# A clipped add of the selective scan moved from VectorE to ScalarE, and eight layer-norm loads issued during the scan

### Which function is being tuned?

```python
# layer 0
xn = layernorm(x)
xp = xn @ W_xproj.T                                    # 64 + 16 + 16 columns
delta = softplus(xp[..., :64] @ W_dt.T + b_dt)
B, C = xp[..., 64:80], xp[..., 80:]
A = -exp(A_log)                                        # 1024 x 16
h[t] = h[t-1] * exp(delta[t] * A) + xn[t] * delta[t] * B[t]     # the scan
y[t] = sum_n h[t] * C[t]
x = x + y + xn * D + complex_linear(xn)
# layer 1
xn = layernorm(x)                                      # the second layer norm
x = x + attention(xn) + fp4_ffn(xn)
```

### What was edited?

The bound min(z + b, 88) becomes 88 - relu(88 - b - z). ScalarE reads the projection z from PSUM with a relu (scale -1, bias 88 - b), at step 10 of the unit before, and the exponential that follows is taken with scale -1 and bias 88. VectorE's instruction at step 8 is gone; once, at the start of the scan, VectorE computes the column 88 - b. Of the second layer norm's loads the first eight, which read the rows of the scan's first half, are issued by SyncE's queue during unit 13's turn in the scan's own list of transfers; their slots lie where the first half's diagonal tiles were.

```diff
+    ("w_b88", 128, 9, F32, 12096),
@@ scan_sync
     for u in range(9, 16):
         x2_piece(P, sp, u)
+        if u == 13:
+            sp.wait_ge(P.sem("sc_dBx"), 128)
+            for i in range(8):
+                xc_load(P, sp, i)
+def xc_load(P, sp, i):
+    sp.dma_start(out=slot(P.t["xc"], i % 8, DM),
+                 in_=P.d["x2_scr"][i * 128:(i + 1) * 128, :]).then_inc(P.sem(f"xc_in{i % 8}"), 16)
+def scan_pre(P, act, u):
+    dc = u % 8
+    if u == 0:
+        act.wait_ge(P.sem("b88_in"), 1)
+    act.wait_ge(P.sem("dt_mm"), u + 1)
+    if u >= 2:
+        act.wait_ge(P.sem("sc_zt"), u - 1)
+    act.activation(P.t["dz_s"][:], P.bank(6, 2), Act.Relu, bias=P.t["w_b88"][:, dc:dc + 1],
+                   scale=-1.0).then_inc(P.sem("dt_pre"), 1)
+    act.drain()
@@ scan_delta
-    act.wait_ge(P.sem("dt_pre"), u + 1)
-    act.activation(P.t["dz_s"][:], P.t["dz_s"][:], Act.Exp)
+    act.activation(P.t["dz_s"][:], P.t["dz_s"][:], Act.Exp, bias=P.t["w_b88"][:, 8:9], scale=-1.0)
@@ scan_scalar
+    scan_pre(P, act, 0)
     scan_delta(P, act, 0)
...
+        if n == 10 and u < 15:
+            scan_pre(P, act, u + 1)
@@ scan_pre on VectorE
-    dve.wait_ge(P.sem("dt_mm"), u + 1)
-    if u >= 2:
-        dve.wait_ge(P.sem("sc_zt"), u - 1)
-    dve.tensor_scalar(P.t["dz_s"][:], P.bank(6, 2), P.t["w_bdt"][:, dc:dc + 1], 88.0,
-                      Alu.add, Alu.min).then_inc(P.sem("dt_pre"), 1)
@@ scan_vector
-    scan_pre(P, dve, 0)
+    dve.memset(t["w_b88"][:, 8:9], 88.0)
+    dve.tensor_scalar(t["w_b88"][:, 0:8], t["w_bdt"][:], -1.0, 88.0, Alu.mult, Alu.add).then_inc(P.sem("b88_in"), 1)
...
-        if n == 8 and u < 15:
-            scan_pre(P, dve, u + 1)
@@ lnc_sync
-    for i in range(NT):
-        if i >= 8:
-            sp.wait_ge(P.sem("lnc_normed"), i - 7)
-        sp.dma_start(out=slot(P.t["xc"], i % 8, DM),
-                     in_=P.d["x2_scr"][i * 128:(i + 1) * 128, :]).then_inc(P.sem(f"xc_in{i % 8}"), 16)
+    for i in range(8, NT):
+        sp.wait_ge(P.sem("lnc_normed"), i - 7)
+        xc_load(P, sp, i)
```

More of the change, by code:

```diff
@@ L129 @@
     ("c_ls", 128, 4, F32, 11680), ("rp_sc", 128, 4, F32, 11712), ("bn6", 128, 24, F32, 11776),
-    ("nmr", 128, 16, F32, 11872), ("mh", 64, 8, F32, 11936), ("dneg", 64, 64, BF16, 11968),
+    ("nmr", 128, 16, F32, 11872), ("mh", 64, 8, F32, 11936), ("dneg", 64, 64, BF16, 11968), ("w_b88", 128, 9, F32, 12096),
     ("xnT", 128, 8 * T, BF16, 12 * K), ("xpb", 96, T, BF16, 84 * K),
@@ L638, in scan_carry @@
              ).then_inc(P.sem("sc_carry"), 1)
-def scan_pre(P, dve, u):
-    dc = u % 8
-    dve.wait_ge(P.sem("dt_mm"), u + 1)
-    if u >= 2:
-        dve.wait_ge(P.sem("sc_zt"), u - 1)
-    dve.tensor_scalar(P.t["dz_s"][:], P.bank(6, 2), P.t["w_bdt"][:, dc:dc + 1], 88.0,
-                      Alu.add, Alu.min).then_inc(P.sem("dt_pre"), 1)
 def scan_u(P, dve, u):
```

### What does the profiler show before the change?

The page is one execution under the profiler, slowest core; times in us unless marked ns, Lnnn a source line. Parts: engine busy times, 40 slices in busy tenths (PEclk is TensorE's granted clock), DMA queues, the critical chain, the costliest instruction groups (busy, mean ns, idle before and its releaser), DMA issues.

```text
span 2219.3 us, 31277 instructions; the slowest of 8 cores (2194.0 to 2219.3 us)
## 1 busy us (share of the span) xinstructions
PE 1606.3 (72%) x9379; PEld 724.2 (33%) x9379; DVE 1695.4 (76%) x1554; ACT 1088.1 (49%) x1638; POOL 1175.2 (53%) x561
## 2 busy tenths in 40 slices
PE   1215766766666762787879887887759899958999
PEld 1113333433333332333332222222214344443444
DVE  6877999999999996599978878898826888860111
ACT  2536666665455442445438789999922333320000
POOL 5166888888888881244455545655513555540000
PEclk8657787787897885889995778889859999988999
DMA  5415110122100108678543333433349333226542
GB/s 154 141 50 95 29 30 20 29 64 61 34 25 20 39 10 204 128 162 184 137 114 94 97 89 110 114 97 103 107 95 192 80 78 78 58 57 158 146 131 93
DMA packets 251509, 205.67 MB, mean 93 GB/s; under 512 B 158289, under 2 KB 206994, under 8 KB 251218
## 3 DMA queue, kind: packets, MB, share of 16 engines
q1 hardware_dynamic: 229570, 193.81, 33.7%
q0 software_dynamic: 20912, 8.72, 3.6%
q10 hardware_dynamic: 864, 1.15, 0.2%
HBM read 112.68 MB, written 58.26 MB: 77 GB/s over the span
## 4 chain that ended last, share of the span: by engine, by line
PE 31%; DVE 22%; issue 11%; ACT 10%; DVEq 9%; DMA 5%; POOL 4%; SPq 4%; POOLq 2%; ACTq 1%
DVE h_s L697 12%; PE ps L1468 7%; PE ps L1380 6%; ACT prob L1260 4%; PE ps L1168 3%; DVEq L738 3%; PE ps L1189 3%; PE ps L1472 3%; POOL hc_s L711 3%; DVEq L766 3%; ACT dA_s L627 2%; DMA swp<-raw 2%; PE ps L1192 2%; DVEq L1048 2%; POOLq L208 2%
## 5 line engine op out<-in xcount | busy, mean ns | idle before, releaser
L711 POOL TENSOR_TENSOR hc_s<-h_s,C_b 128x1024 bf16<-128x1024 f32 x256 | 549.6, 2147 | 115.4 <-DVE h_s L697 89.4
L1260 ACT ACTIVATE prob<-ps,shf_s 128x512 bf16<-128x512 f32 (+3 forms) x640 | 351.7, 656 | 41.8 <-PE ps L1172 28.0
L627 ACT ACTIVATE dA_s<-delta_b,w_acol 128x1024 bf16<-128x1024 bf16 x256 | 291.3, 1141 | 136.1 <-DVE h_s L697 135.0
L786 POOL TENSOR_TENSOR q_w<-q_r,q_ns 128x1024 bf16<-128x1024 f32 (+1 forms) x132 | 247.6, 1876 | 184.6 <-DVE q_r L769 167.9
L535 PE MATMUL ps<-diag,uT_s 128*128 128x128 bf16 x2048 | 187.9, 246 | 209.6 <-DVE h_s L697 207.4
L750 POOL TENSOR_TENSOR q_v<-q_v,q_rs 128x1024 f32<-128x1024 f32 (+1 forms) x84 | 201.7, 2402 | 245.6 <-DVE q_rs L742 245.5
L697 DVE TENSOR_TENSOR_SCAN h_s<-dA_s,carry,ps 128x1024 f32<-128x1024 bf16 x128 | 289.7, 2325 | 8.2 <-PE ps L535 7.9
L697 DVE TENSOR_TENSOR_SCAN h_s<-dA_s,ps 128x1024 f32<-128x1024 bf16 x128 | 282.8, 2264 | 16.0 <-PE ps L535 14.6
L535 PEld LDWEIGHTS ps<-diag,uT_s 128*128 128x128 bf16 x2048 | 147.8, 111 | 336.2 <-issue 333.4
L769 DVE SCALAR_TENSOR_TENSOR q_r<-q_sq,q_v 128x1024 f32<-128x1024 f32 (+1 forms) x84 | 187.2, 2229 | 12.6 <-issue 1.0
L1380 PE MATMUL ps<-wg_b,xqT 128*128 128x512 bf16 (+1 forms) x768 | 170.7, 366 | 30.4 <-DMA xqT<-xq_scr 18.3
(11 more groups left out here) (139 smaller groups left out, 2419.7 us busy)
## 6 DMA issues: line engine op xcount, KB each, us to landing
q_v<-w_gate SPq DMA_DIRECT2D x22, 512.0 KB, 4.0
q_v<-w_up SPq DMA_DIRECT2D x22, 512.0 KB, 4.0
hq_scr<-q_w SPq DMA_DIRECT2D x40, 256.0 KB, 2.2
xa<-x SPq DMA_DIRECT2D x16, 512.0 KB, 9.9
C_b<-c_scr SPq DMA_DIRECT2D x32, 256.0 KB, 6.5
xp_s<-x SPq DMA_DIRECT2D x16, 512.0 KB, 4.8
x_scr<-xp_s SPq DMA_DIRECT2D x16, 512.0 KB, 3.2
xc<-x_scr SPq DMA_DIRECT2D x16, 512.0 KB, 10.6
```

The source lines that it names most:

```text
L627: act.activation(slot(t["dA_s"], s % 3, HF), slot(t["delta_b"], u % 2, HF), Act.Exp, scale=t["w_acol"][:, dc * 16 + n:dc * 16 + n + 1]).th ...
L711: pool.tensor_tensor(slot(P.t["hc_s"], s % 5, HF), slot(P.t["h_s"], s % 3, HF), slot(P.t["C_b"], n, HF), Alu.mult).then_inc(P.sem("sc_hc"), 1)
L786: pool.tensor_tensor(blocks(slot(P.t["q_w"], k % 3, 1024)[:, 0:w], w), blocks(slot(P.t["q_r"], k % 2, 1024)[:, 0:w], w), ns, Alu.mult).the ...
L1260: act.activation(slot(P.t["prob"], (2 * V + hh) % 8, 512)[:, lo:512], P.bank(2 * (V % 2) + hh)[:, lo:512], Act.Exp, bias=P.t["shf_s"][:, c ...
```

### How fast was the old version?

| | |
|---|---|
| time, median of 3 runs | 2224.16 us (2223.71 to 2229.65) |
| the profiled execution: its time, and span of its slowest core | 2220.8 us, 2219.3 us |
| spans of the 8 cores in it | 2194.0 to 2219.3 us |
| VectorE (DVE) busy over the span | 1695.4 us, 76% |
| TensorE (PE) | 1606.3 us, 72% |
| GpSimd (POOL) | 1175.2 us, 53% |
| ScalarE (ACT) | 1088.1 us, 49% |

### What happened to the run time?

New time over old: 0.989, so faster.

The changed kernel took 2201.21 us, the median of four runs (2196.39 to 2206.59), against 2224.16 us before; the ratio of the runs of one series is 0.989, with a 95% interval of 0.9853 to 0.9927.

A forecast was written before the change was run, and what follows sets the result against it. VectorE was taken to set the scan's pace; 17.7 us from the scan plus 5.1 us from the layer norm gave 22.8 us, so 2224.2 - 22.8 = 2201.4 us. Predicted 2201 us, range 2193 to 2212.

The forecast's parts named there:

- ScalarE has room for the relu: Scan: ScalarE takes a relu of about 1.1 us per unit out of idle time, and VectorE remains the limit.
- The way to the slower side: Scan: relu waiting for TensorE's projection delays dA, 15 units lose 2.2 us each, 33 us; kernel 2234 us; slower 0.04.
- The 1.83 us for which ScalarE sat idle: Scan, step after the relu's place: ScalarE idled 1.83 us until a scan step ended, so it can carry the relu.
- each dA more than a step of 2.2 us early: Scan: each dA tile is made more than one 2.2 us step before it is wanted, so ScalarE can carry the relu.
- The 17.7 us in the scan: Scan: 15 clipped adds of 1.18 us leave VectorE, 17.7 us, nearly all expected back.
- The layer norm's 5.1 us: Second layer norm: eight early loads save 4.2 us at the start and 0.9 us at the second tile, 5.1 us.
- VectorE would start at once, 4.2 us earlier: Second layer norm: with eight tiles in place VectorE starts at about 844.6 instead of 848.82, which gives 4.2 us.
- save 0.9 us at the second tile: Second layer norm: VectorE's wait of 0.92 us for the second x tile goes away, 0.9 us.
- the later loads hidden: Second layer norm: the other eight loads start earlier by as much and should stay hidden behind two groups of work.

### Why was the prediction right?

**The main cause.** VectorE sets the pace of the scan, and the change takes 15 clipped adds of 1.18 us off it. This was measured in kernels whose last two stages use plain loads in place of transposing ones. With the adds alone put back into the changed kernel, their results unused, the kernel took 21.8 us more (2205.5 against 2183.7 us); with the relu moved to ScalarE and the loads left in their old place it took 22.5 us less than the kernel without either (2188.7 against 2211.2 us). The forecast was 2201 us and 2201.21 us were measured. That close a hit is luck: in the profiled executions the scan gave 4.4 us more than was forecast for it and the layer norm 1.3 us less, the stages behind it took 11.9 us that nobody had forecast, and the four times of the changed kernel alone lie 10 us apart (2196.39 to 2206.59).

**ScalarE has room for the relu.** It was forecast that ScalarE would take about 1.1 us per unit out of idle time and make nobody wait. That held: the relu takes 1.09 to 1.12 us, dA follows 0.14 us behind it, and a scan with both the relu and the old add takes 658.0 us, no more than the 658.4 us with the add alone. The way to the slower side, in which the relu holds up dA until each unit loses a step, did not occur: the relu did wait for TensorE's projection in the units of the second half, 2.8 to 4.0 us per core in all, but the dA of step 10, ahead of which it stands, was ready at least 1.40 us before VectorE took it, in every unit of every core (at least 3.15 us in the kernel before). The room was less than the prediction read, though. The 1.83 us for which ScalarE sat idle held the 1.18 us of VectorE's add, which the change removes; in the kernel before, it then sat idle for 0.64 us ahead of its next copy of the carry (the state kept for the second half of the tokens):

```profile
491.30 0.19 ACT L637 COPY carry<-h_s 128x1 f32<-128x1 f32 x1 [0.64 <-DVE h_s L697]
```

In the changed kernel the relu fills what is left of both: no idle time before the one copy and 0.15 us before the other. Nor is each dA more than a step of 2.2 us early, as the forecast had it: in the kernel before that held in every unit for steps 3 to 11 and 14 alone, while at step 0 it was as little as 0.28 us. The relu stands where there was room.

The Trainium skill, in "ScalarE: Activation LUTs", section "Rules for kernel authors", tells authors to put relu, min and add on VectorE rather than ScalarE, as VectorE is up to about 3 times faster per element in bf16. No run here has this operation in bf16. Here the operand is f32 in PSUM; VectorE's clipped add took 1.26 us and ScalarE's relu 1.09 to 1.12 us, and VectorE was the engine that set the pace, so the measurement decides the other way.

**The 17.7 us in the scan were too few.** This term of the sum was mis-sized: all cores gained about 22 us there (657.7 to 635.6 us on the mean). It priced the add by its own time on VectorE, which was right (17.6 us), and took the waits between the steps as they were. But behind its add of x VectorE sits idle for 1.1 to 1.3 us on the mean, nearly always for TensorE, whenever TensorE's granted clock is 0.50 at that moment, and for at most 0.09 us when it is higher. With the clipped add, in units of 40.4 us on the mean, this place met the low clock in 112 of 120 turns; without it, in units of 39.0 us, in 77 of 120. That is 4.4 low turns fewer per core, and the idle time there fell from 16.0 to 12.3 us, most of what the add's own time leaves open. That these waits come and go with the add is shown by putting it back (110 of 120, 16.5 us); that the low clock meets another point because the unit's length changed is what this suggests, but no run varied the length by itself.

**The layer norm's 5.1 us.** It was forecast that VectorE would start at once, 4.2 us earlier, and save 0.9 us at the second tile, with the later loads hidden. The first part held: the stretch to the first normalized tile fell from 17.7 to 12.2 us. The second did not quite: the second eight loads are still bound to tiles being normalized, and VectorE, now earlier, waited 1.00 and 2.11 us for tiles 10 and 11 on the slowest core; the stretch from the first to the last normalized tile grew by 1.7 us on the mean of the cores, and by 0.5 us in the kernels with plain loads. In time the early loads were worth 5.0 us next to the relu and 5.7 us next to relu and add, so the term was right, with a larger gain at the start and a loss behind it.

**What stays open.** In the one profiled execution of the changed kernel the stages behind the layer norm were 11.9 us longer than in that of the kernel before, 4.8 us of it in the gate and up products. With plain loads in the last two stages the same comparison gave 0.5 us. Gate and up took 305.5 to 305.9 us on every core of four kernels with plain loads; with transposing loads it took 307.9 to 315.5 us on the cores of one execution before, and 314.7 to 318.9 us on those of one after. So with transposing loads this stage differs by several us even between the cores of one execution; how much it varies from one execution to the next was not tried. The 4.4 us of the 11.9 us that lie in the projections and in attention, ahead of those loads, were 0.6 us in the kernels with plain loads, so nothing shows them to be a steady effect of the change. Such variation would explain why the full kernel gained 23 us and the one with plain loads 27.5 us, but the interval of the full comparison (0.9853 to 0.9927, or 16 to 33 us) holds both.

### What carries over to other kernels?

On the engine that sets the pace, price an instruction by the distance from its start to the next one's start, and then ask which waits recur in every turn of the loop, since they can change when the turn becomes shorter. Here the adds' own 17.6 us brought 22 us, because a wait for TensorE became rarer; another loop could as well gain such waits. Count them and look at the granted clock where they stand.

An instruction of 1.1 us went to another engine at no cost here, because that engine's idle time in the two steps behind it held it; count only the idle time that is left once the pace-setting engine has become faster. Putting the old instruction back with its result unused prices it together with the waits that hang on it. When loads are moved ahead of a fence, look at the next loads in line: here they kept their old trigger, and part of the wait moved to them.

### What was not expected of the hardware?

- In the kernel before, TensorE's granted clock went between 1.00 and 0.50 within each of the 120 units of about 40 us, and one and the same instruction met the low level nearly every time: in 112 of 120 turns before, in 77 of 120 after 1.2 us of VectorE's work had left the turn. The bias product (two matrix products that put the bias into the sum) there took 0.60 us at the high level and 1.03 us at the low one.
- ScalarE's exponential over 128x1024 f32 elements took 1.04 us with no bias and 1.13 us with the bias read from a column in SBUF and a scale of -1. The Trainium skill, in "ScalarE: Activation LUTs", section "What ACT_TABLE_LOAD costs", gives about 280 ns plus 0.833 ns per element with such a bias, an estimate of 1.13 us for 1024 elements; the trace agrees with its 1.131 to 1.148 us.
